# Attention over a dense adjacency: which engine forms the low half of the probabilities, and which engine flips the adjacency bytes

## The chip, the core and the metric

One core of a Trainium2 chip runs the whole program. The metric is the device time of one execution in microseconds (us). Five engines work side by side, each with its own instruction stream: TensorE (PE, matrix products; PEld is its weight load), VectorE (DVE), ScalarE (ACT), GpSimd (POOL) and SyncE (SP, which here only issues DMAs). They wait for one another through semaphores that finished instructions count up.

## What is computed

There are 4096 nodes with 256 features each, and a boolean 4096 x 4096 adjacency. The first layer is a gather with a small two-stage network; the change doesn't touch it. The second layer is masked attention:

```
h = relu(layernorm(x))
q = h @ Wq.T;  k = h @ Wk.T;  v = h @ Wv.T
mask = adj.T
scores = where(mask, q @ k.T, -1e30)
attn = where(mask, softmax(scores, axis=1), 0)
x = x + attn @ v
```

## The kernel before

Layer 0 takes the first 540 us or so, layer 1 the rest; only layer 1 is touched. It takes the queries in NC = 8 chunks of CH = 512, and for each chunk the keys in KT = 32 tiles of 128. A step is one key tile k of one chunk c. Operands are split into a high and a low float16 half, so that a product of three float16 matmuls is nearly as exact as float32.

Two chunks are in flight. While the probabilities of chunk c are formed and multiplied with the values, the scores of chunk c+1 are formed for the same k. Each engine has its own program, written out by hand, and its instructions run in that order:

- TensorE, `chunk(c)`, for each k: `scores(c+1, k)` is 6 matmuls (L1273) into one of QK_RING = 2 banks, so it waits until VectorE has masked step k-2. At k = 1 and 7 `t_product` (L1260) prepares chunk c+2. `values(c, k - LAG)` with LAG = 4 is 12 matmuls, from the high half (L1285, L1287) and the low half (L1289) of the probabilities; it waits for `p_lo_done`. At k = 4, 8, 12, 16 it transposes the finished rows of chunk c-1 (L1313) and at k = 6, 10, 14, 18 projects them (L1319). `values(c, 0)` also waits until ScalarE has evacuated the sums of chunk c-1. Near the end of a chunk stand `transpose_max` (L1298) and `spread_max` (L1304), with which the maximum of each query reaches all partitions.
- VectorE, `chunk(c)`: first `shift` for k = 0 and 1, then for each k: `mask(c+1, k)` (L1069, bank and adjacency into `s_all`; every fourth is preceded by `flip`, L1057, that turns four tiles of adjacency bytes into their negation with one xor on words), `shift(c, k + AHEAD)` (L1107, score minus maximum into the ring `p_32`, AHEAD = 2), `running_max(c+1, k)` (L1081; a copy, L1079, at k = 0). At k = 0 follows `sums(c-1)` (L1117, L1119), at k = 3 and 9 `split_t` (L1043), at k = 7, 11, 15, 19 `add_x2` (L1128). The chunk ends with `move_t` (L1050), `maxima` (L1085 to L1093) and `copy_max` (L1100).
- ScalarE, `chunk(c)`, for each k: `exps` is the exponential in place in `p_32` (L1196) and its rounding to float16 `p_hi` (L1202). At k = 0 follows `evacuate(c-1)` (L1210), which waits for `sums`; at k = 2 and 8 `round_t` (L1186, L1191); at k = 5, 9, 13, 17 `copy_ot` (L1217).
- GpSimd: `low(c, k)` (L1028), `p_lo = p_32 - p_hi`, for every step of every chunk. It waits for `p_hi_done` and for the ring slot, that is for `values` of step k-8.
- SyncE: loads of adjacency (L978), four tiles of 128 x 512 bytes each, into two slots; a load waits until the slot before it has been flipped.

Chunk 0 has its masks done ahead, in a loop without probabilities. The last chunk has no scores: it holds only probabilities, values and output. Chunks 1 to 5 run in a hardware loop, chunks 0, 6 and 7 are written out.

## Time and profile before

| | us |
|---|---|
| median of 3 runs | 1298.82 (1297.85 to 1298.91) |
| span of the profiled execution | 1294.8 |
| around the span | 4.0 |
| PE busy | 1153.8 (89%) |
| DVE busy | 1181.1 (91%) |
| ACT busy | 648.0 (50%) |
| POOL busy | 534.3 (41%) |

A row of the timeline gives the start of an instruction, how long it took, its engine and line, what it wrote and read, and in brackets how long the engine had been idle and what ended that. Instructions of one engine overlap a little: the next starts some 0.08 us before the one before it is shown to end, so the distance from start to start is what an instruction costs its engine. Equal neighbours are merged, with their count at the end. Matmuls are pipelined too: a matmul of 512 columns lasts 0.38 us, but the next starts 0.215 us later. A row of the windows gives, after the stretch and its length, busy time and count for PE, PEld, DVE, ACT and POOL, then the granted TensorE clock as a share of full speed, the DMA share and GB/s.

### The profile page before, as it was taken

The page shows a single profiled execution, that of the slowest core. Times are in us where ns is not written, and L with a number is a line of the kernel's source. Part 1 is how long each engine was busy: PE and PEld are TensorE (multiplying, and loading weights), DVE is VectorE, ACT ScalarE, POOL GpSimd, SP SyncE. Part 2 cuts the span into 40 slices and gives each one's busy share as a digit, 9 for nine tenths or more (in the row PEclk, how much of TensorE's full clock was granted, in tenths as well). Part 3 has the DMA queues.
Part 4 walks back from the last instruction along what each step waited for, and adds up shares of the span by engine and source line. Part 5 has one row for each costly group of instructions (what it writes and reads, how often), then busy time and mean ns, then how long its engine had stood idle before and what let it go on. Part 6 is the DMA issues. An engine that isn't in the chain of part 4 may idle for free.

```text
span 1294.8 us, 20924 instructions
## 1 busy us (share of the span) xinstructions
PE 1153.8 (89%) x6801; PEld 702.2 (54%) x6801; DVE 1181.1 (91%) x1701; ACT 648.0 (50%) x903; POOL 534.3 (41%) x419
## 2 busy tenths in 40 slices
PE   0668697987979899979999999999999999989988
PEld 0324253533535355436666666666666656656776
DVE  8998989999999973999999989989989989999894
ACT  5755452636355322225555555555555555455495
POOL 5424433527253320014444434434434434444386
PEclk9979898989989899999999999999999999999999
DMA  9965261634525020210000200100100100100101
GB/s 227 226 172 131 82 138 57 162 79 115 134 93 129 33 62 28 66 49 25 26 26 20 61 19 24 57 16 24 57 16 24 57 16 24 57 25 17 42 1 49
DMA packets 86366, 86.32 MB, mean 67 GB/s; under 512 B 3873, under 2 KB 78898, under 8 KB 86322
## 3 DMA queue, kind: packets, MB, share of 16 engines
q1 hardware_dynamic: 86322, 85.75, 25.3%
q8 instruction: 25, 0.41, 0.1%
q14 instruction: 19, 0.16, 0.0%
HBM read 68.96 MB, written 12.58 MB: 63 GB/s over the span
## 4 chain that ended last, share of the span: by engine, by line
PE 57%; DVE 23%; issue 13%; ACT 2%; DMA 2%; POOL 2%; DVEq 1%; SPq 0%; POOLq 0%; ACTq 0%
PE banks L1273 18%; PE banks L791 8%; PE banks L1285 7%; PE banks L1289 7%; PE banks L1287 7%; DVE small L558 6%; DVE small L1081 4%; DVE small L510 4%; PE banks L821 3%; PE banks L831 3%; PE banks L1319 2%; POOL small L1028 1%; DVE small L1107 1%; DMA adj_pair<-in_adj 1%; DVE adj_pair L1057 1%
## 5 line engine op out<-in xcount | busy, mean ns | idle before, releaser
L1028 POOL TENSOR_TENSOR small<-small 128x512 f16<-128x512 f32 x256 | 330.7, 1297 | 414.8 <-ACT small L1202 398.0
L1273 PE MATMUL banks<-small,h2t 128*128 128x512 f16 x1536 | 369.7, 380 | 19.9 <-DVE big L1069 17.8
L1196 ACT ACTIVATE small<-small,exp_bias,exp_scale 128x512 f32<-128x512 f32 x256 | 207.5, 811 | 266.8 <-DVE small L1107 266.8
L791 PE MATMUL banks<-small,big 128*128 128x512 f16 x1024 | 259.1, 409 | 64.0 <-DVE small L558 62.0
L1285 PE MATMUL banks<-v_hi,small 128*128 128x257 f16 x1024 | 280.7, 274 | 4.2 <-ACT rows_c L1210 3.6
L1289 PE MATMUL banks<-v_hi,small 128*128 128x257 f16 x1024 | 280.4, 274 | 0.0
L1287 PE MATMUL banks<-v_lo,small 128*128 128x256 f16 x1024 | 280.0, 273 | 0.0
L1081 DVE TENSOR_TENSOR small<-small,big 128x512 f32<-128x512 f32 x248 | 269.3, 1086 | 0.5
L1273 PEld LDWEIGHTS banks<-small,h2t 128*128 128x128 f16 x1536 | 147.9, 98 | 169.7 <-DVE big L1069 31.7
L1107 DVE TENSOR_TENSOR small<-big,small 128x512 f32<-128x512 f32 x256 | 230.3, 910 | 3.1 <-DVE small L1100 3.0
L558 DVE SCALAR_TENSOR_TENSOR small<-small,j_col,big 128x512 f16<-128x512 f32 x256 | 209.2, 877 | 16.5 <-ACT small L677 13.5
L791 PEld LDWEIGHTS banks<-small,big 128*128 128x128 f16 x1024 | 101.3, 103 | 213.5 <-DVE small L558 88.8
L1069 DVE SCALAR_TENSOR_TENSOR big<-adj_pair,banks 128x512 f32<-128x512 uint8 x256 | 173.7, 679 | 11.5 <-DVE adj_pair L1057 8.4
L672 ACT ACTIVATE small<-small,half_col 128x2048 int8<-128x2048 f16 x64 | 128.1, 2001 | 83.5 <-DVE small L510 82.3
L1202 ACT ACTIVATE small<-small 128x512 f16<-128x512 f32 x256 | 161.3, 630 | 10.9
L510 DVE TENSOR_TENSOR_SCAN small<-adj_pair 128x2048 f16<-128x2048 uint8 x32 | 146.2, 4573 | 4.6 <-DMA adj_pair<-in_adj 3.5
L1285 PEld LDWEIGHTS banks<-v_hi,small 128*128 128x128 f16 x1024 | 100.5, 98 | 40.3 <-POOL small L1028 7.6
L1287 PEld LDWEIGHTS banks<-v_lo,small 128*128 128x128 f16 x1024 | 100.6, 98 | 33.9 <-issue 0.3
L1289 PEld LDWEIGHTS banks<-v_hi,small 128*128 128x128 f16 x1024 | 100.5, 98 | 12.9
L423 POOL TENSOR_TENSOR rows_a<-rows_a,b_b 128x256 f32<-128x256 f32 x32 | 39.6, 1266 | 90.5 <-DMA rows_a<-in_x 90.5
L402 POOL TENSOR_TENSOR pool_pad<-sixteen 128x1 f32<-128x1 f32 x32 | 45.5, 1422 | 67.9 <-DVE small L551 57.2
L408 POOL TENSOR_TENSOR fill_need<-sixteen,small 128x1 f32<-128x1 f32 x32 | 21.8, 683 | 97.0 <-DVE small L510 96.1
(126 smaller groups left out, 887.6 us busy)
## 6 DMA issues: line engine op xcount, KB each, us to landing
adj_pair<-in_adj SPq DMA_DIRECT2D x32, 512.0 KB, 3.5
big<-in_adj SPq DMA_DIRECT2D x32, 512.0 KB, 9.2
adj_pair<-in_adj SPq DMA_DIRECT2D x64, 256.0 KB, 2.7
h2t<-in_x SPq DMA_DIRECT2D x8, 512.0 KB, 10.0
h_scratch<-big SPq DMA_DIRECT2D x8, 512.0 KB, 7.3
small<-h_scratch SPq DMA_DIRECT2D x8, 512.0 KB, 11.8
rows_a<-in_x SPq DMA_DIRECT2D x8, 512.0 KB, 4.7
x_scratch<-rows_b SPq DMA_DIRECT2D x8, 512.0 KB, 3.2
```

Source lines behind the costliest of these rows:

```text
L510: nc.vector.tensor_tensor_scan(cum[:, t % 2, :], pairs[:, :, 0], pairs[:, :, 1], 0.0, ALU.add, ALU.add).then_inc(scanned, 1)
L558: nc.vector.scalar_tensor_tensor(st[:, k % ST_RING, :], thr_b[:, :], j_col[:, k:k + 1], adj_t[:, k // 4, :, k % 4], ALU.is_ge, ALU.mult)\
L791: last = nc.tensor.matmul(res_ps[:, h, :], h_j[:, k, s, h * P:(h + 1) * P], st[:, k % ST_RING, :], start=(k == 0 and s == 0), stop=False)
L1028: nc.gpsimd.tensor_tensor(p_lo[:, slot, :], p_32[:, slot, :], p_hi[:, slot, :], ALU.subtract)\
L1069: nc.vector.scalar_tensor_tensor(s_all[:, k, :], not_adj[:, k // KL % 2, k % KL, :], NEG, qk_ps[k % QK_RING][:, :], ALU.mult, ALU.add).the ...
L1081: nc.vector.tensor_tensor(s_max[:, :], s_max[:, :], s_all[:, k, :], ALU.max).then_inc(maxed, 1)
L1107: nc.vector.tensor_tensor(p_32[:, k % X_RING, :], s_all[:, k, :], max_b[:, :], ALU.subtract)\
L1196: nc.scalar.activation(p_32[:, slot, :], p_32[:, slot, :], ACT.Exp, bias=exp_bias[:, :], scale=exp_scale[:, :])\
L1273: last = nc.tensor.matmul(qk_ps[k % QK_RING][:, :], h2t[:, h, s, k * P:(k + 1) * P], t_q[:, h, u, :], start=(n == 0), stop=(n == 5))
L1285: nc.tensor.matmul(pv_ps[t][:, 0:D + 1], p_hi[:, slot, q], v_hi[:, k, 0:D + 1], start=(k == 0), stop=False)
L1287: nc.tensor.matmul(pv_ps[t][:, 0:D], p_hi[:, slot, q], v_lo[:, k, :], start=False, stop=False, skip_group_check=True)
L1289: last = nc.tensor.matmul(pv_ps[t][:, 0:D + 1], p_lo[:, slot, q], v_hi[:, k, 0:D + 1], start=False, stop=(k == KT - 1))
```

## The change

VectorE forms the low half: `low` moves from GpSimd's program into VectorE's, behind `running_max` of each step and ahead of `sums`, `split_t` and `add_x2`. GpSimd is left with one memset in layer 1. The negation of the adjacency bytes moves from VectorE to ScalarE for chunks 1 to 7, as a copy with scale -1 and bias 1, one for four tiles: `flip(c+1, n)` for n = 1 to 7 behind `exps` of step 4n-3 and `flip(c+2, 0)` behind step 29; `flip(1, 0)` stands ahead of chunk 0. For chunk 0 VectorE still does it, with a semaphore of its own, and SyncE's loads wait on the one or the other.

```diff
--- before.py
+++ after.py
@@ -953,6 +953,7 @@
 
     adj_loaded = [sem(f"adj_loaded{i}") for i in range(2)]
     bias_set = sem("bias_set")
+    first_flipped = sem("first_flipped")
     flipped, qk_done, masked, maxed = sem("flipped"), sem("qk_done"), sem("masked"), sem("maxed")
     t_done, t_rounded, t_split, t_copied, t_moved = sem("t_done"), sem("t_rounded"), sem("t_split"), sem("t_copied"), sem("t_moved")
     max_tr, max_red, max_dg, max_bc, max_ready = sem("max_tr"), sem("max_red"), sem("max_dg"), sem("max_bc"), sem("max_ready")
@@ -962,6 +963,8 @@
 
     LOADS = KT // KL
     T_AT = [1, 7]
+    FLIP_AT = [4 * n - 3 for n in range(1, LOADS)]
+    NEXT_FLIP_AT = 29
     TR_AT = [4, 8, 12, 16]
     PROJ_AT = [6, 10, 14, 18]
     LAST_TR_AT = [4, 11, 18, 25]
@@ -973,8 +976,11 @@
     def sync(sp, finish):
         def load_adj(c, n, slot):
 
-            if not (is0(c) and is0(n, 1)):
-                sp.wait_ge(flipped, c * LOADS + n - 1)
+            if isinstance(c, int) and (c == 0 or c == 1 and n < 2):
+                if c == 1 or n >= 2:
+                    sp.wait_ge(first_flipped, c * LOADS + n - 1)
+            else:
+                sp.wait_ge(flipped, (c - 1) * LOADS + n - 1)
             sp.dma_start(adj_m[:, slot, :, :], adj[bass.ds(n * (KL * P), KL * P), bass.ds(c * CH, CH)]
                          .rearrange("(k p) q -> p k q", p=P)).then_inc(adj_loaded[slot], 16)
 
@@ -1003,7 +1009,8 @@
             if n == 3:
                 values_stored()
         load_x2(0)
-        load_chunk(1)
+        for n in range(LOADS):
+            load_adj(1, n, n % 2)
         with sp.Fori(2, NC) as c:
             load_chunk(c)
             store(c - 2)
@@ -1019,21 +1026,6 @@
     def pool(pool):
         nc.gpsimd.memset(exp_bias[:, :], math.log(P_SCALE)).then_inc(bias_set, 1)
 
-        def low(c, k):
-
-            slot = k % X_RING
-            pool.wait_ge(p_hi_done, KT * c + k + 1)
-            if not (is0(c) and k < X_RING):
-                pool.wait_ge(pv_done, KT * c + k - X_RING + 1)
-            nc.gpsimd.tensor_tensor(p_lo[:, slot, :], p_32[:, slot, :], p_hi[:, slot, :], ALU.subtract)\
-                .then_inc(p_lo_done, 1)
-
-        for k in range(KT):
-            low(0, k)
-        with pool.Fori(1, NC) as c:
-            for k in range(KT):
-                low(c, k)
-
     def vector(dve, finish):
         rs_seq = Chain(dve, rs_chain, 1)
 
@@ -1057,12 +1049,15 @@
             nc.vector.tensor_single_scalar(
                 not_adj[:, n % 2, :, :].rearrange("p k q -> p (k q)").bitcast(U32),
                 adj_m[:, n % 2, :, :].rearrange("p k q -> p (k q)").bitcast(U32),
-                0x01010101, ALU.bitwise_xor).then_inc(flipped, 1)
+                0x01010101, ALU.bitwise_xor).then_inc(first_flipped, 1)
 
         def mask(c, k):
             if k % KL == 0:
-                flip(c, k // KL)
-                dve.wait_ge(flipped, LOADS * c + k // KL + 1)
+                if is0(c):
+                    flip(c, k // KL)
+                    dve.wait_ge(first_flipped, k // KL + 1)
+                else:
+                    dve.wait_ge(flipped, LOADS * (c - 1) + k // KL + 1)
             if not is0(c):
                 dve.wait_ge(shifted, KT * (c - 1) + k + 1)
             dve.wait_ge(qk_done, KT * c + k + 1)
@@ -1107,6 +1102,15 @@
             nc.vector.tensor_tensor(p_32[:, k % X_RING, :], s_all[:, k, :], max_b[:, :], ALU.subtract)\
                 .then_inc(shifted, 1)
 
+        def low(c, k):
+
+            slot = k % X_RING
+            dve.wait_ge(p_hi_done, KT * c + k + 1)
+            if not (is0(c) and k < X_RING):
+                dve.wait_ge(pv_done, KT * c + k - X_RING + 1)
+            nc.vector.tensor_tensor(p_lo[:, slot, :], p_32[:, slot, :], p_hi[:, slot, :], ALU.subtract)\
+                .then_inc(p_lo_done, 1)
+
         def sums(c):
 
             dve.wait_ge(pv_done, KT * (c + 1))
@@ -1139,6 +1143,7 @@
                     shift(c, k + AHEAD)
                 if more:
                     running_max(c + 1, k)
+                low(c, k)
                 if not first and k == 0:
                     sums(c - 1)
                 if more2 and k - 2 in T_AT:
@@ -1202,6 +1207,13 @@
             nc.scalar.activation(p_hi[:, slot, :], p_32[:, slot, :], ACT.Copy)\
                 .then_inc(p_hi_done, 1)
 
+        def flip(c, n):
+
+            act.wait_ge(adj_loaded[n % 2], 16 * (LOADS // 2 * c + n // 2 + 1))
+            act.wait_ge(masked, KT * c + KL * (n - 1))
+            nc.scalar.activation(not_adj[:, n % 2, :, :], adj_m[:, n % 2, :, :], ACT.Copy, bias=1.0, scale=-1.0)\
+                .then_inc(flipped, 1)
+
         def evacuate(c):
             act.wait_ge(rs_ready, c + 1)
             if not is0(c):
@@ -1221,6 +1233,10 @@
             tr_at = TR_AT if more else LAST_TR_AT
             for k in range(KT):
                 exps(c, k)
+                if more and k in FLIP_AT:
+                    flip(c + 1, FLIP_AT.index(k) + 1)
+                if more2 and k == NEXT_FLIP_AT:
+                    flip(c + 2, 0)
                 if not first and k == 0:
                     evacuate(c - 1)
                 if more2 and k - 1 in T_AT:
@@ -1238,6 +1254,7 @@
         ln2_rows()
         copy_h2t()
         act.wait_ge(bias_set, 1)
+        flip(1, 0)
         chunk(0, first=True)
         with act.Fori(1, NC - 2) as c:
             chunk(c)
```

## Rows read from the trace of the kernel before

**Rows 1.** The page: busy times, then the chain that ended last, by engine.

```profile
PE 1153.8 (89%) x6801; PEld 702.2 (54%) x6801; DVE 1181.1 (91%) x1701; ACT 648.0 (50%) x903; POOL 534.3 (41%) x419
PE 57%; DVE 23%; issue 13%; ACT 2%; DMA 2%; POOL 2%; DVEq 1%; SPq 0%; POOLq 0%; ACTq 0%
```

**Rows 2.** Windows, one pass of the loop, chunk 4 (columns as explained above).

```profile
946.00:1040.00 94.00, 91.39 (x616) 60.95 (x614) 90.02 (x123) 50.88 (x76) 40.02 (x32) 1.00 0.11 33
```

**Rows 3.** Timeline, the middle of chunk 3: VectorE, GpSimd, two batches of scores.

```profile
908.58 0.68 DVE L1107 TENSOR_TENSOR small<-big,small 128x512 f32<-128x512 f32 x1
909.18 1.64 DVE L1081 TENSOR_TENSOR small<-small,big 128x512 f32<-128x512 f32 x1
...
909.05 1.23 POOL L1028 TENSOR_TENSOR small<-small 128x512 f16<-128x512 f32 x1 [2.13 <-ACT small L1202]
...
908.94 1.46 PE L1273 MATMUL banks<-small,h2t 128*128 128x512 f16 x6
911.55 0.81 PE L1273 MATMUL banks<-small,h2t 128*128 128x512 f16 x3
```

**Rows 4.** Timeline, the start of chunk 3: VectorE, then ScalarE, then TensorE.

```profile
850.56 0.69 DVE L1100 COPY small<-banks 128x512 f32<-128x512 f32 x1 [1.73 <-PE banks L1304]
851.87 1.29 DVE L1107 TENSOR_TENSOR small<-big,small 128x512 f32<-128x512 f32 x2 [0.61 <-DVE small L1100]
...
856.77 0.69 DVE L1069 SCALAR_TENSOR_TENSOR big<-adj_pair,banks 128x512 f32<-128x512 uint8 x1
...
856.89 1.57 ACT L1210 ACTIVATE rows_c<-banks,r_sum 128x256 f32<-128x256 f32 x4 [2.74 <-DVE r_sum L1119]
858.33 0.83 ACT L1196 ACTIVATE small<-small,exp_bias,exp_scale 128x512 f32<-128x512 f32 x1
...
857.52 1.47 PE L1273 MATMUL banks<-small,h2t 128*128 128x512 f16 x6 [0.50 <-DVE big L1069]
859.32 1.47 PE L1273 MATMUL banks<-small,h2t 128*128 128x512 f16 x6 [0.33 <-DVE big L1069]
866.49 0.82 PE L1273 MATMUL banks<-small,h2t 128*128 128x512 f16 x3 [1.56 <-DVE big L1069]
876.87 0.41 PE L1313 MATMUL banks<-ident,rows_c 128*128 128x128 f32 x2 [0.21 <-DVE rows_b L1128]
```

**Rows 5.** Groups of instructions by form: count, busy us, mean ns, idle before.

```profile
L1043 DVE TENSOR_TENSOR small<-small 128x512 f16<-128x512 f32 x16 | 10.9, 680 | 16.7 <-ACT small L1191 16.7
L1202 ACT ACTIVATE small<-small 128x512 f16<-128x512 f32 x256 | 161.3, 630 | 10.9
L729 ACT ACTIVATE big<-h2t 128x1024 f16<-128x1024 f32 x8 | 8.5, 1057 | 0.3
L672 ACT ACTIVATE small<-small,half_col 128x2048 int8<-128x2048 f16 x64 | 128.1, 2001 | 83.5 <-DVE small L510 82.3
```

**Rows 6.** Chunk 0: its late scores on the timeline, and a window.

```profile
573.57 0.81 ACT L1196 ACTIVATE small<-small,exp_bias,exp_scale 128x512 f32<-128x512 f32 x1
586.36 0.82 PE L1273 MATMUL banks<-small,h2t 128*128 128x512 f16 x3 [0.24 <-DVE big L1069]
...
578.00:584.00 6.00, 4.96 (x22) 2.63 (x23) 6.00 (x8) 5.01 (x8) 4.29 (x4) 0.72 0.01 3
```

**Rows 7.** Timeline, TensorE's waits in chunk 1 (first row) and chunk 6.

```profile
675.66 0.60 PE L1273 MATMUL banks<-small,h2t 128*128 128x512 f16 x2 [0.55 <-DVE big L1069]
...
1150.73 1.47 PE L1273 MATMUL banks<-small,h2t 128*128 128x512 f16 x6 [0.74 <-DVE big L1069]
1161.06 0.41 PE L1313 MATMUL banks<-ident,rows_c 128*128 128x128 f32 x2 [1.46 <-DVE rows_b L1128]
```

**Rows 8.** Timeline, the last chunk: first values, GpSimd's stream, VectorE behind the last values.

```profile
1234.73 0.37 PE L1285 MATMUL banks<-v_hi,small 128*128 128x257 f16 x1 [3.57 <-ACT rows_c L1210]
...
1236.11 45.97 POOL L1028 TENSOR_TENSOR small<-small 128x512 f16<-128x512 f32 x31 [1.52 <-ACT small L1202]
...
1285.54 0.35 DVE L1117 TENSOR_SCALAR r_sum<-banks 128x1 f32<-128x1 f32 x4 [6.17 <-PE banks L1289]
```

## The prediction, made before the changed kernel ran

> **What bounds the kernel now.** I read the page's busy times first. VectorE and TensorE are busy to almost the same share, 91% and 89%, and the chain that ended last runs mostly over TensorE (57%), with 23% on VectorE [rows 1]. Such shares don't say which engine sets the pace, so I went to one pass of the loop and its timeline.
>
> In the middle of a chunk a step's batch of scores starts at 908.94 and the next at 911.55: 2.61 us a step, with no idle time in front of either [rows 3]. That is TensorE's own work: 6 matmuls of scores (1.29 us) and 12 of values (1.31 us). VectorE keeps up, but only just, because GpSimd holds it up. A `shift` takes 0.68 us and its successor starts 0.60 us after it (908.58, 909.18). The `running_max` at 909.18 takes 1.64 us, since GpSimd's `low` has run since 909.05 [rows 3]. So in the middle of a chunk TensorE is the bound, and VectorE's stretched instructions are hidden.
>
> The Trainium skill (SBUF — State Buffer, SBUF: two separate sides) says the same of these rows: VectorE with two SBUF inputs and GpSimd exclude each other for a whole instruction. Taken alone, it would promise some 1.0 us for each stretched instruction; by the rows above that is worth nothing where TensorE paces.
>
> TensorE waits for VectorE only at the start of a chunk. In one pass it is busy 91.4 of 94 us [rows 2]. Its waits at the start of chunk 3 end at 857.52, 859.32 and 866.49 (scores, for the mask) and at 876.87 (transpose, for `add_x2`), with 0.50, 0.33, 1.56 and 0.21 us shown [rows 4]. Counted from start to start they are 0.66, 0.51, 1.72 and 0.37: 3.3 us. The four passes at 760, 856, 951 and 1046 are alike to 0.05 us. So all that can be won in the loop is 3.3 us a pass, and the question is what the start of a chunk looks like afterwards.
>
> **The change, part by part.** *VectorE in the middle.* `low` has the form of `split_t`, float32 minus float16 into float16, at 0.68 us [rows 5] and 0.60 from start to start. The step becomes four instructions of 0.60, 2.40 us, below TensorE's 2.61. Bounds for `low`: 0.60 below, and 1.64, the stretched row, above; I take 0.60 because the one thing that stretched the rows is gone. The extras of a chunk (two `split_t`, four `add_x2` of 0.41) stand against larger extras of TensorE. The flips leave, 0.42 us each if undisturbed. Sum in the middle: 0.
>
> *ScalarE.* A flip is a copy of 2048 elements. No copy of bytes is in the trace. Copies of 512 and 1024 elements take 0.63 and 1.06 us [rows 5], so 2048 take 1.06 + 2 x 0.43 = 1.9, and 1.8 from start to start; bounds are 1.06 below and the 2.00 of the 2048-element sign [rows 5] above. ScalarE then has 32 x 1.44 + 8 x 1.8 + 5 = 66 us of work in a pass of 95. In the middle a flip delays `exps` of the next step, but `low` asks for it over 8 us after its `shift`, and flip with two such steps takes under 5. It costs nothing there. Each flip is ready three steps before its mask. Loads are asked for as before, one slot ahead, and have some 8 steps.
>
> *The start of a chunk.* Here TensorE has no values for four steps and could take a step in 1.29 us, and VectorE sets the pace; `low` now waits there on ScalarE, and behind it on VectorE are `sums` and the next `mask`. I follow chunk 3 from `copy_max` at 850.56 [rows 4]:
> - The two shifts start at 851.87 as before. No flip stands ahead of the mask (0.63 us saved), and the first copy isn't stretched (1.38 becomes 0.42). `low` of step 0 adds 0.60. The second mask starts at 855.8 in place of 856.77, and its scores at once at 856.86 in place of 857.52: 0.66 won.
> - ScalarE's evacuation starts at 855.9 in place of 856.89, the next `exps` at 857.35 in place of 858.33, and its rounding ends at 858.9. VectorE, which has been waiting, does `low` of step 1 at 859.0 and the mask of step 2 from 859.6 to 860.3. Scores 4 start at 860.35, not 859.32: TensorE has waited 2.2 us.
> - ScalarE: the flip, 858.8 to 860.65, then `exps` of step 2, rounded by 862.2, so `low` at 862.3, mask 3 by 863.6. TensorE, after scores 4, values 0 and a transpose (863.15), waits 0.45.
> - ScalarE: `round_t` 1.15 us, `exps` of step 3, rounded by 864.8; `low` 864.9, `split_t` 865.5, mask 4 by 866.8. Scores 6 start at 866.85, after a wait of 0.6.
> - Before they started at 866.49, and 0.37 was lost later at 876.87. After, `add_x2` is in time. 866.85 against 866.86: nothing won or lost.
> So one stall is traded for another of the same 3.3 us, in which VectorE waits for ScalarE rather than for GpSimd.
>
> *The other passes*, in the same way. Chunk 1 had smaller waits before, 0.55 us [rows 7] where chunk 3 has 1.56, so it loses 0.5. Chunks 2 to 5: 0 each (-0.2 together). Chunk 0 has no evacuation; from its first exponential at 573.57 the count of the same instructions puts mask 4's end at 584.2, and scores 6 started at 586.36 [rows 6]: -2.1. Chunk 6 has no `round_t` or `split_t`: scores 6 start 1151.35 in place of 1150.73, but the 1.62 us before the transpose at 1161.06 go [rows 7]: -1.0.
>
> *The last chunk.* GpSimd's stream sets the pace, 45.97 us for 31 [rows 8], 1.48 each. TensorE needs 1.31 a step, and 1.08 for each of four transposes with projection. After, ScalarE paces with 1.37, and `low` no longer trails it. But `sums` now stands behind `low` of step 0: the first values start 1.1 us later, 1235.8 in place of 1234.73. From step 1, ready at 1237.8, TensorE has 31 x 1.31 + 4.3 = 45 us and a little for a clock that is low there: values end at 1283.3, where `sums` stood at 1285.54 [rows 8]. -2.1, and the 9.3 us behind that stay.
>
> Sum: 0.5 - 0.2 - 2.1 - 1.0 - 2.1 = -4.9. Against it I set 0.6 for the clock at one of the starts (below): -4.3. The profiled span of 1294.8 becomes 1290.5. The 4.0 around it stay, and the span with them is 1298.8, the median to 0.1: 1294.5.
>
> **The rivals.** *Only the loop counts (no change).* The gains of the ends are the ones I have counted least closely. If the last chunk stays bound by TensorE, which starts 1.1 us later and colder, and chunk 0 wins only 1, the sum is +0.5 - 0.2 - 1.0 - 1.0 - 0.5 = -2.2, with the clock about -1.5: 1297.3. For it: the last chunk's TensorE was already near its own pace. Against: 1.48 is plainly more than 1.37.
>
> *The clock falls at the starts (slower).* TensorE's longest wait in a pass grows from 1.7 us to 2.2. In chunk 0 a wait of 2.1 us with shorter ones around it was followed by a fall from 2.4 to 1.2 GHz: the granted clock from 578 to 584 is 0.72 [rows 6], which is 0.28 x 6 = 1.7 us of full clock lost, while the loop, with waits up to 1.7 us, kept 1.00 [rows 2]. If each of the six starts had that and none of it fell into the waits behind, it were +10 and the sum +5.3: 1304.1. It decides from about three starts of six on. The Trainium skill (TensorE: Matmul & The Clock Gate, The HAM clock gate) has the clock fall after idleness and in step with nothing in the program. By it some starts may be hit and others not, and executions may differ.
>
> *VectorE becomes the bound (slower).* If `low` or the waits in front of it cost over 0.81 us from start to start, the step passes 2.61, and each 0.1 us above costs 28 x 7 x 0.1 = 20 us. At 0.9: 1314. Against: `shift`, with as many waits, has 0.60.
>
> *The release is worth more.* If ScalarE's flip is at its lower bound and the waits at the start shrink by 0.8 us, seven starts give 5 more: 1289.5.
>
> **How the numbers follow.** The forecast, 1294.5, has 0.50; its own range is 1292 to 1296.5. No change 0.27, the clock 0.12, VectorE as the bound 0.05, more gain 0.06. A measurement of this kernel can tell 0.2% (2.6 us) from none, so faster means under 1296.2. Faster: nearly all of the forecast's half, and the larger gain, 0.54. Within: 0.31. Slower, over 1301.4: 0.15. The range of 8 in 10 leaves out the ends of both slow cases and the larger gain: 1291 to 1301.5.
>
> **What would show it right or wrong.** In the profile after, in the middle of a chunk: VectorE's four instructions at 0.60 spacing with idle time in front of the mask, waiting for TensorE, and batches of scores 2.61 us apart. At the start of a chunk: `low` waiting for L1202, one wait of TensorE of 2.2 us and two of about 0.5. Flips on ScalarE of 1.9 us. A pass of 95.2 us as before. A last chunk about 2 us shorter. I am wrong if the pass is over 0.5 us shorter or longer, if the granted clock in the loop is under 1.00, or if `low` is over 0.7 us.

## The result, and the profile after

The changed kernel is slower. Its median is 1308.98 us (1307.4 to 1310.4), beside 1298.87 us for the kernel before: a ratio of 1.0083, 95% interval 1.0065 to 1.0101. That is 10.1 us more, where I had forecast 4.3 less, and it lies outside the range of 1291.0 to 1301.5.

The page after, section 1 (the line that answers to [rows 1]), then its instruction queue from section 3 (packets, MB, share):

```profile
PE 1155.7 (88%) x6801; PEld 706.7 (54%) x6801; DVE 1143.3 (87%) x1901; ACT 739.9 (57%) x959; POOL 202.7 (16%) x163
...
q14 instruction: 40, 0.33, 0.1%
```

The same queue in the page of before:

```profile
q14 instruction: 19, 0.16, 0.0%
```

VectorE is busy 38 us less than before, TensorE 2 us more, and ScalarE, which took the flips, 92 us more but only 57% of the span. Still the profiled span is 12.7 us longer (1307.5 for 1294.8). So the time went into waiting. The instruction queue, over which instructions are fetched, moved 40 packets rather than 19, some 8 KB each.

The groups after, by form (count, busy us, mean ns, idle before), for the operations that the change touches, and then one row of the waits (us in all, times, longest):

```profile
L1111 DVE TENSOR_TENSOR small<-small 128x512 f16<-128x512 f32 x256 | 175.2, 684 | 19.3 <-ACT small L1207 17.4
L1102 DVE TENSOR_TENSOR small<-big,small 128x512 f32<-128x512 f32 x256 | 174.2, 683 | 13.4 <-issue 12.7 <-DVE small L1095 0.6
L1076 DVE TENSOR_TENSOR small<-small,big 128x512 f32<-128x512 f32 x248 | 170.9, 689 | 0.5
L1214 ACT ACTIVATE adj_pair<-adj_pair 128x2048 uint8<-128x2048 uint8 x56 | 106.0, 1894 | 19.4 <-DVE big L1064 19.4
...
DVE small L1102 <- issue: 12.7, 4, 3.3
```

The parts that I had priced are there at their prices: `low` (now L1111) 0.684 us, the flip on ScalarE (L1214) 1.894 us, `running_max` (L1076) no longer stretched (689 ns). What I hadn't priced is in the second and the last row. Ahead of `shift` (L1102) VectorE is idle 12.7 us in all, in only 4 places, "<- issue": it waits for no other engine.

Where these four places are, the timeline shows at the start of chunk 3 (VectorE, then TensorE's waits), the stretch of [rows 4]:

```profile
851.90 0.69 DVE L1095 COPY small<-banks 128x512 f32<-128x512 f32 x1 [1.72 <-PE banks L1321]
855.78 1.29 DVE L1102 TENSOR_TENSOR small<-big,small 128x512 f32<-128x512 f32 x2 [3.19 <-issue]
856.99 0.68 DVE L1064 SCALAR_TENSOR_TENSOR big<-adj_pair,banks 128x512 f32<-128x512 uint8 x1
...
857.73 1.47 PE L1290 MATMUL banks<-small,h2t 128*128 128x512 f16 x6 [0.66 <-DVE big L1064]
860.44 1.47 PE L1290 MATMUL banks<-small,h2t 128*128 128x512 f16 x6 [1.24 <-DVE big L1064]
864.19 1.47 PE L1290 MATMUL banks<-small,h2t 128*128 128x512 f16 x6 [2.28 <-DVE big L1064]
867.44 1.47 PE L1290 MATMUL banks<-small,h2t 128*128 128x512 f16 x6 [0.24 <-DVE big L1064]
870.63 1.47 PE L1290 MATMUL banks<-small,h2t 128*128 128x512 f16 x6 [0.41 <-DVE big L1064]
873.66 1.13 PE L1336 MATMUL banks<-wvt,small 128*128 128x256 f32 x4 [0.25 <-ACT small L1229]
```

Between `copy_max` and the first `shift` lies the end of one pass of the hardware loop: here VectorE's program jumps back. Before, it was idle 0.61 us there [rows 4]; after, 3.19. Four jumps, at the starts of chunks 2 to 5, four waits. TensorE feels each as the waits of 0.66 and 1.24, and then comes the wait that I had worked out, 2.28.

In one such gap, from 851.5 to 856.0, this is all that the DMA queues of the kernel after moved:

```profile
q14 instruction: 1, 0.01, 0.7%
```

At the other three jumps it is the same, one such packet in the gap. And the gap isn't the only place. From the first of these jumps to the end of the loop's last pass, 753.8 to 1147.0, the queue moved this:

```profile
q14 instruction: 20, 0.16, 0.1%
```

That is five packets in each of the four passes behind a jump. Before, the same four passes (748 to 1138) have none.

The middle of a chunk is as forecast (timeline after, chunk 3):

```profile
870.49 0.69 DVE L1102 TENSOR_TENSOR small<-big,small 128x512 f32<-128x512 f32 x1
871.10 0.68 DVE L1076 TENSOR_TENSOR small<-small,big 128x512 f32<-128x512 f32 x1
871.70 0.68 DVE L1111 TENSOR_TENSOR small<-small 128x512 f16<-128x512 f32 x1
872.30 0.68 DVE L1064 SCALAR_TENSOR_TENSOR big<-adj_pair,banks 128x512 f32<-128x512 uint8 x1
...
871.45 1.89 ACT L1214 ACTIVATE adj_pair<-adj_pair 128x2048 uint8<-128x2048 uint8 x1
873.25 0.36 ACT L1229 ACTIVATE small<-banks 128x256 f32<-128x256 f32 x1
```

VectorE's instructions follow one another at 0.60. The last two rows show one thing more: `copy_ot` (L1229) stands behind a flip, and for it the projection at 873.66 waited.

The distance from one `copy_max` to the next gives the length of each chunk. The profiles compared below are in the table too; each number is a difference of two starts in the timeline, the last one of the span's end and a start, in us:

| | c0 | c1 | c2 | c3 | c4 | c5 | c6 | c7 to the end |
|---|---|---|---|---|---|---|---|---|
| before | 90.27 | 94.31 | 95.20 | 95.20 | 95.20 | 95.20 | 93.73 | 64.9 |
| after | 87.31 | 95.58 | 98.12 | 98.05 | 97.98 | 98.36 | 94.33 | 66.9 |
| e1_written_out | 87.31 | 95.69 | 95.67 | 95.69 | 95.67 | 95.68 | 93.60 | 65.3 |
| e3_flips_only | 89.13 | 97.63 | 95.94 | 95.94 | 95.94 | 97.63 | 93.46 | 66.2 |
| e6_flip1_early | 87.32 | 94.06 | 95.74 | 95.74 | 95.73 | 95.74 | 94.39 | 66.9 |
| e8_arranged | 87.31 | 93.47 | 93.46 | 93.47 | 93.46 | 93.47 | 92.11 | 65.1 |
| e9_flips_arranged | 88.76 | 93.64 | 93.65 | 93.64 | 93.64 | 93.64 | 92.70 | 64.6 |

Chunks 2 to 5 are 2.8 to 3.2 us longer after: 11.7 of the 12.7 us. What the other chunks lost and won nearly cancels.

### The profile page after: what moved, and what is told of

Read it like the earlier page. It is cut to its first block, busy times and chain, and to the rows that moved or that the text cites. A ratio compares the mean times of both kernels' runs of the same rounds, so it can differ in the third digit from the quotient of the medians.

```text
span 1307.5 us, 20656 instructions
## 1 busy us (share of the span) xinstructions
PE 1155.7 (88%) x6801; PEld 706.7 (54%) x6801; DVE 1143.3 (87%) x1901; ACT 739.9 (57%) x959; POOL 202.7 (16%) x163
## 4 chain that ended last, share of the span: by engine, by line
PE 62%; DVE 19%; issue 10%; ACT 5%; DMA 3%; DVEq 1%; POOL 0%; ACTq 0%; SPq 0%; POOLq 0%
PE banks L1290 20%; PE banks L791 8%; PE banks L1302 8%; PE banks L1304 8%; PE banks L1306 8%; DVE small L558 6%; DVE small L510 5%; DMA adj_pair<-in_adj 2%; PE banks L1336 2%; ACT small L1201 2%; PE banks L821 2%; PE banks L831 2%; DVE small L1076 1%; PE banks L1277 1%; ACT adj_pair L1214 1%
## 5 line engine op out<-in xcount | busy, mean ns | idle before, releaser
L791 PE MATMUL banks<-small,big 128*128 128x512 f16 x1024 | 255.9, 405 | 66.2 <-DVE small L558 64.4
L558 DVE SCALAR_TENSOR_TENSOR small<-small,j_col,big 128x512 f16<-128x512 f32 x256 | 209.6, 879 | 14.5 <-ACT small L677 11.5
L1111 DVE TENSOR_TENSOR small<-small 128x512 f16<-128x512 f32 x256 | 175.2, 684 | 19.3 <-ACT small L1207 17.4
L1102 DVE TENSOR_TENSOR small<-big,small 128x512 f32<-128x512 f32 x256 | 174.2, 683 | 13.4 <-issue 12.7
L1076 DVE TENSOR_TENSOR small<-small,big 128x512 f32<-128x512 f32 x248 | 170.9, 689 | 0.5
L1207 ACT ACTIVATE small<-small 128x512 f16<-128x512 f32 x256 | 161.3, 630 | 10.9
L1214 ACT ACTIVATE adj_pair<-adj_pair 128x2048 uint8<-128x2048 uint8 x56 | 106.0, 1894 | 19.4 <-DVE big L1064 19.4
L403 POOL CAST fill_na<-adj_pair 128x16 f16<-128x16 uint8 x32 | 59.9, 1872 | 0.0
L821 PE MATMUL banks<-small 128*128 128x512 f32 x128 | 57.0, 598 | 0.0
```

Of the source, the lines that this page charges most:

```text
L558: nc.vector.scalar_tensor_tensor(st[:, k % ST_RING, :], thr_b[:, :], j_col[:, k:k + 1], adj_t[:, k // 4, :, k % 4], ALU.is_ge, ALU.mult)\
L791: last = nc.tensor.matmul(res_ps[:, h, :], h_j[:, k, s, h * P:(h + 1) * P], st[:, k % ST_RING, :], start=(k == 0 and s == 0), stop=False)
L1076: nc.vector.tensor_tensor(s_max[:, :], s_max[:, :], s_all[:, k, :], ALU.max).then_inc(maxed, 1)
L1102: nc.vector.tensor_tensor(p_32[:, k % X_RING, :], s_all[:, k, :], max_b[:, :], ALU.subtract)\
L1111: nc.vector.tensor_tensor(p_lo[:, slot, :], p_32[:, slot, :], p_hi[:, slot, :], ALU.subtract)\
```

## The experiments

My theory after the first look: the wait belongs to the jump back of VectorE's loop, and it comes from the length of the loop's body. The compiled program holds 295 VectorE instructions in one pass before, waits that stand by themselves among them, and 339 after (32 `low` and their waits, less the flips and theirs). The rivals: the new order of work makes the wait, or the whole loss is in the waits for ScalarE and the clock.

### The loop written out

```diff
--- after.py
+++ e1_written_out.py
-        with dve.Fori(1, NC - 2) as c:
+        for c in range(1, NC - 2):
             chunk(c)
```

> The changed kernel with one edit: VectorE's loop over chunks 1 to 5 of layer 1 is written out, so that its program has no jump back there. Computes the reference in full. Theory A (the jump back to a longer loop body makes VectorE wait for its own instructions, 3.2 us behind copy_max in four passes): the idle time of some 3.2 us ahead of the first shift goes, passes fall from 98.1 to about 95.2 us, the time from 1309 to about 1298. Rival B (the waits of low for ScalarE at the start of a chunk are what costs, and the 3.2 us are hidden by TensorE's slack): passes stay near 98, the time stays near 1309.

Measured: 1298.05 us, ratio to before 1.0003 (0.9992 to 1.0014). VectorE at the start of chunk 3, and TensorE's waits in that chunk:

```profile
849.88 0.69 DVE L1095 COPY small<-banks 128x512 f32<-128x512 f32 x1 [1.65 <-PE banks L1321]
850.61 1.29 DVE L1102 TENSOR_TENSOR small<-big,small 128x512 f32<-128x512 f32 x2
...
859.81 1.47 PE L1290 MATMUL banks<-small,h2t 128*128 128x512 f16 x6 [2.17 <-DVE big L1064]
863.05 1.47 PE L1290 MATMUL banks<-small,h2t 128*128 128x512 f16 x6 [0.24 <-DVE big L1064]
866.25 1.47 PE L1290 MATMUL banks<-small,h2t 128*128 128x512 f16 x6 [0.41 <-DVE big L1064]
869.28 1.13 PE L1336 MATMUL banks<-wvt,small 128*128 128x256 f32 x4 [0.25 <-ACT small L1229]
```

The same instructions in the same order, without a jump: the idle time is gone (and with it the 0.61 of before), chunks 2 to 5 are 2.45, 2.36, 2.31 and 2.68 us shorter than after, 9.8 in all, and the two ratios to before differ by 0.0080, some 10.4 us. The slowdown is the jump's. Fetching by itself isn't: written out, the program moves more instruction packets than before (29 in the run, 19 before, and two in chunk 3), and VectorE waits for none of them. What remains is no gain, and that I had forecast wrongly as well.

### The body shorter, and the old kernel's body longer

e2 keeps the loop and all the work, and drops two waits of VectorE that others imply (`low` has already waited for `p_hi_done`, and a rounding of ScalarE for `pv_done`). The body is then 275 long.

```diff
--- after.py
+++ e2_fewer_waits.py
                 dve.wait_ge(p_lo_done, KT * c + k - X_RING + 1)
-                dve.wait_ge(p_hi_done, KT * c + k - X_RING + 1)
...
             dve.wait_ge(p_hi_done, KT * c + k + 1)
-            if not (is0(c) and k < X_RING):
-                dve.wait_ge(pv_done, KT * c + k - X_RING + 1)
```

> The changed kernel with two waits taken out of VectorE's program that other waits already imply (shift's on p_hi_done, low's on pv_done). Its loop body falls from 339 to 275 instructions of its stream (before: 295). Computes the reference in full. Theory A with the body's length as the cause: the 3.2 us go, 98.1 us a pass become about 95, the time about 1298. If the place of the body in the stream counts rather than its length, the wait may stay. Rival B: no change, 1309.

Measured: 1298.63 us, ratio 1.0005 (0.9995 to 1.0014); 0.55 us ahead of the first `shift`; 18 instruction packets, none of them in the loop's last four passes. The shorter body is as good as no jump.

e5 goes the other way: the kernel before, with `low` and flips where they were, and a body of 339 by waits that are met long before (31 instructions in the compiled program) and by 13 small memsets of a column of `max_col` that nobody reads then.

```diff
--- before.py
+++ e5_padded_before.py
         def shift(c, k):
+            if not isinstance(c, int) and k >= AHEAD:
+                dve.wait_ge(exped, KT * c + k - 7)
+                dve.wait_ge(pv_done, KT * c + k - 10)
+                dve.wait_ge(qk_done, KT * c + k - 7)
...
                     running_max(c + 1, k)
+                if not isinstance(c, int) and 12 <= k < 25:
+                    nc.vector.memset(max_col[:, 0:1], 0.0)
```

> The kernel before, with VectorE's loop body in layer 1 lengthened from 295 to 339 instructions, as long as in the changed kernel: 31 by waits that are always met already, and 13 by memsets of one column of max_col, which is dead there. Computes the reference in full. Theory A, by length alone: VectorE waits some 3 us behind copy_max in four passes, a pass grows from 95.2 to about 98, the time to about 1310. Rival B, or a cause in the place of the body: about 1299 to 1301 (13 memsets of 0.06 us in the middle of a chunk are hidden).

Measured: 1308.41 us, ratio 1.0084 (1.0067 to 1.0101), which is the changed kernel's ratio. Its timeline at the start of chunk 3, and its instruction queue in the page:

```profile
852.49 0.69 DVE L1100 COPY small<-banks 128x512 f32<-128x512 f32 x1 [1.72 <-PE banks L1310]
856.26 1.29 DVE L1111 TENSOR_TENSOR small<-big,small 128x512 f32<-128x512 f32 x2 [3.07 <-issue]
...
q14 instruction: 39, 0.32, 0.1%
```

So neither `low` nor the flips are needed for the loss: 44 idle instructions in the old kernel make a wait of 3.07 us at the same place, with five packets a pass as after, and 20 more in the run.

Three more kernels pad the body of before with 8, 20 and 32 memsets, to find where it begins:

```diff
--- before.py
+++ e10_body_303.py
+                if not isinstance(c, int) and 12 <= k < 20:
+                    nc.vector.memset(max_col[:, 0:1], 0.0)
--- before.py
+++ e11_body_315.py
+                if not isinstance(c, int) and 6 <= k < 26:
+                    nc.vector.memset(max_col[:, 0:1], 0.0)
--- before.py
+++ e12_body_327.py
+                if not isinstance(c, int) and 8 <= k < 14:
+                    nc.vector.memset(max_col[:, 1 + k % 3:2 + k % 3], 0.0)
...
+                if not isinstance(c, int) and k < 26:
+                    nc.vector.memset(max_col[:, 0:1], 0.0)
```

> The kernel before with 8 memsets of one dead column of max_col in VectorE's loop body of layer 1: 303 instructions of the stream instead of 295. If the wait at the jump back grows with the body's length from here on, the idle time ahead of the first shift in four passes is 0.7 to 1.5 us in place of 0.61; if there is a step, 0.6 or about 3.2. The time: 1299, or up to 1310 with the full wait.

> As e10_body_303 with 20 memsets: 315 instructions. If the wait grows with length, it lies between e10's and the 3.2 us of 339 instructions, about 1.5 to 2.5; if there is a step, 0.6 or about 3.2.

> The kernel before with 32 small memsets of VectorE's unused columns of max_col in its loop body, 327 instructions in all, between the 315 that cost nothing and the 339 that cost 10.5 us. If the wait at the jump back sets in as a step below 327, the idle time ahead of the first shift of a pass is 3.1 to 3.3 us in four passes, the time about 1308 us and the instruction packets 39 or 40. If it sets in above 327: 0.3 to 0.6 us, about 1297.5, and 19 packets. If it grows with the length from 315 on, rather than in a step: some 1.9 us a jump and about 1303.

Measured: 1297.33 us (ratio 0.9996, 0.9985 to 1.0007), 1296.96 (0.9994, 0.9983 to 1.0004) and 1298.36 (1.0006, 0.9996 to 1.0016), each with 19 instruction packets. The longest of the three at the start of chunk 3:

```profile
852.11 0.69 DVE L1100 COPY small<-banks 128x512 f32<-128x512 f32 x1 [1.72 <-PE banks L1308]
853.41 1.29 DVE L1107 TENSOR_TENSOR small<-big,small 128x512 f32<-128x512 f32 x2 [0.61 <-DVE small L1100]
```

At 327 the idle time is still 0.61, as at 295, no packet is moved in the loop's last four passes, and chunks 2 to 5 are 95.3 us long: 32 memsets cost 0.1 us a chunk. At 339 it is 3.1 to 3.3. So it doesn't grow with the length; it sets in between 327 and 339 instructions, as a step, in this program. These kernels, e5 and before have the same program ahead of the loop, so among them only the length changes. Whether another place of the body in the instruction stream would shift the step was not tried.

### Each half of the change alone

e4 moves `low` alone, and leaves the flips on VectorE; one implied wait is dropped in `shift` and one in `low`, so that the body has 295 instructions and the jump costs nothing. e3 moves the flips alone, and leaves `low` on GpSimd.

```diff
--- before.py
+++ e4_low_fewer_waits.py
-        for k in range(KT):
-            low(0, k)
-        with pool.Fori(1, NC) as c:
-            for k in range(KT):
-                low(c, k)
...
                 dve.wait_ge(p_lo_done, KT * c + k - X_RING + 1)
-                dve.wait_ge(p_hi_done, KT * c + k - X_RING + 1)
...
                     running_max(c + 1, k)
+                low(c, k)
--- after.py
+++ e3_flips_only.py
                     running_max(c + 1, k)
-                low(c, k)
...
+        for k in range(KT):
+            low(0, k)
+        with pool.Fori(1, NC) as c:
+            for k in range(KT):
+                low(c, k)
```

> The other half of the change alone: VectorE forms the low half and also keeps the flips; ScalarE is as before. The two implied waits are taken out, so that VectorE's loop body has 295 instructions, as many as before, and the jump back should cost nothing. Computes the reference in full. If ScalarE's flips are what cost in the changed kernel beside the jump (theory C), this is faster than e2_fewer_waits by about 0.5 us a pass: 1295 or less. If the place of low between ScalarE's rounding and the next mask is enough (theory D), a pass stays at 95.2 to 95.7 and the time at 1298.

> Half of the change alone: ScalarE flips the adjacency for chunks 1 to 7, GpSimd keeps low. VectorE's body is 275 instructions long, so theory A expects no wait behind copy_max. VectorE is relieved at the start of a chunk of the 0.42 us flip and of the 1.41 us flip that GpSimd stretched, and never waits for ScalarE's rounding there. Expected waits of TensorE at the start: 1 to 1.5 us in place of 3.3, a pass of 93 us, the time 1285 to 1290, faster than before. If the flip on ScalarE (1.9 us) is itself what holds up a start of a chunk (rival C), values wait for low instead and the time is 1299 or more.

Measured: `low` alone 1298.96 us, ratio 1.001 (1.0001 to 1.002), with 0.55 us at the jump. TensorE's one long wait at the start of a chunk is 2.29 us there, the clock fell behind it in four of the loop's five chunks and at the start of chunk 6, and the one chunk without a fall lasts 95.16 us, the next-shortest 95.89. The flips alone 1302.84, ratio 1.0034 (1.0023 to 1.0045): slower, without any wait at the jump (0.61 us, as before), where I had expected 1285 to 1290. TensorE's first two waits in chunk 3, its third as it stands in chunk 5 (2.30 us in chunk 3 too), and the window behind that:

```profile
860.69 1.47 PE L1295 MATMUL banks<-small,h2t 128*128 128x512 f16 x6 [0.33 <-DVE big L1079]
867.03 1.25 PE L1295 MATMUL banks<-small,h2t 128*128 128x512 f16 x5 [0.73 <-DVE big L1079]
...
1063.99 1.13 PE L1341 MATMUL banks<-wvt,small 128*128 128x256 f32 x4 [2.30 <-ACT small L1234]
...
1065.00:1071.00 6.00, 6.00 (x28) 2.95 (x27) 4.13 (x6) 4.58 (x8) 4.15 (x3) 0.72 0.15 44
```

The scores hardly wait; the projection waits 2.30 us for `copy_ot` (L1234), which stands behind the flip of step 5 on ScalarE. The granted clock in the window is 0.72, TensorE having waited 2.30 us just before, and two chunks with such a fall last 97.63 us rather than 95.94: one fall costs 1.7 us where nothing behind it waits anyway. In the other three chunks of the loop the same wait was followed by none.

### Putting the order right

Both waits for ScalarE can be avoided by order alone. e6 is e2 with `flip(c, 1)` one chunk earlier, behind step 31, so that no flip stands in the start of a chunk. e7 is e2 with `low` last in its step, behind `sums`, `split_t` and `add_x2`. e8 has both, and the flips behind `copy_ot`. e9 has the order of e8 for the flips, but `low` on GpSimd.

```diff
--- e2_fewer_waits.py
+++ e8_arranged.py
-    FLIP_AT = [4 * n - 3 for n in range(1, LOADS)]
-    NEXT_FLIP_AT = 29
+    FLIP_AT = [4 * n - 3 for n in range(2, LOADS)]
+    NEXT_FLIP_AT = [29, 31]
...
                     running_max(c + 1, k)
-                low(c, k)
                 if not first and k == 0:
                     sums(c - 1)
...
+                low(c, k)
...
                 exps(c, k)
-                if more and k in FLIP_AT:
-                    flip(c + 1, FLIP_AT.index(k) + 1)
-                if more2 and k == NEXT_FLIP_AT:
-                    flip(c + 2, 0)
...
+                if more and k in FLIP_AT:
+                    flip(c + 1, FLIP_AT.index(k) + 2)
+                if more2 and k in NEXT_FLIP_AT:
+                    flip(c + 2, NEXT_FLIP_AT.index(k))
...
         flip(1, 0)
+        flip(1, 1)
```

> e2_fewer_waits with one edit: ScalarE flips load 1 of the next chunk behind step 31, where it is idle, and not behind step 1. Theory C (at the start of a chunk ScalarE's chain of evacuation, exponentials and this flip paces VectorE's low and so the masks): the waits of TensorE ahead of scores 5 and 6 (0.24 and 0.41 us) go, that ahead of scores 4 (2.17) stays, a pass falls by 0.8 to 1.0 us to about 94.7, the time to about 1293. If the flip doesn't pace the start: 1298.

> e2_fewer_waits with one edit: low stands last in each step of VectorE, behind sums, split_t and add_x2. Computes the reference in full. If sums behind low was a term by itself, TensorE's wait ahead of scores 4 falls from 2.2 to about 1.6 us, the last chunk is 1 to 1.5 us shorter, and the time is 1293 to 1295 (e2: 1298.6). If e8's gain came only from flip 1 and the clock, it stays at 1298.

> e6_flip1_early with two more edits: low stands last in each step of VectorE, behind sums, split_t and add_x2, and the flips stand behind copy_ot on ScalarE. Computes the reference in full. If sums behind low is a term of its own (0.6 us a chunk start, and in the last chunk the wait of the transpose for add_x2, 1.0 us), it is 4 to 6 us faster than e6: a pass of about 94.0, the time about 1288. If not, it equals e6.

> e3_flips_only (GpSimd keeps low) with flip 1 behind step 31 and the flips behind copy_ot. In e3 TensorE waited 2.30 us a pass ahead of the first projection for ScalarE's copy_ot, which stands behind a flip. Theory C: that wait and part of the 0.33 and 0.73 at the start go, a pass falls from 95.9 to about 93.4 us, the time to about 1286, faster than the kernel before. If GpSimd's low is what holds the start there, the wait moves to the values and the time stays above 1295.

Measured: e6 1296.63 us, ratio 0.9985 (0.9973 to 0.9996); e7 1291.48, 0.9949 (0.9933 to 0.9966); e8 1284.35, 0.9889 (0.9873 to 0.9906); e9 1287.27, 0.9919 (0.9902 to 0.9935). e9 came out about as expected, e7 and e8 won more than I had expected, and e6 less (I had 1293).

e6 shows the clock at its dearest (timeline and window at the start of chunk 3):

```profile
856.06 2.25 PE L1288 MATMUL banks<-small,h2t 128*128 128x512 f16 x6 [2.06 <-DVE big L1064]
...
856.00:862.00 6.00, 5.94 (x28) 3.32 (x29) 6.00 (x12) 5.64 (x10) 0.00 (x0) 0.72 0.00 0
```

Six scores take 2.25 us in place of 1.47. Chunk 1, without the fall, lasts 94.06 us, chunks 2 to 5, with it, 95.74. In e2 these chunks last 95.58 and the clock falls in none: the earlier flip wins 1.5 us a chunk, and in this execution the clock took it back. e8 at the same place:

```profile
853.32 0.69 DVE L1108 TENSOR_TENSOR small<-small 128x512 f16<-128x512 f32 x1 [0.78 <-ACT small L1204]
...
854.67 1.47 PE L1288 MATMUL banks<-small,h2t 128*128 128x512 f16 x6 [1.46 <-DVE big L1064]
```

With `sums` ahead of `low`, ScalarE starts its evacuation earlier, TensorE's one wait shrinks to 1.46 us, no fall of the clock follows, and a chunk lasts 93.47 us in place of 95.20. Of the 2.3 us a chunk by which e8 beats e6, 1.7 are the fall that it doesn't have, and 0.6 the order. e8 beats both kernels, by 14.1 us and 24.6. e9 has nearly all of it: what pays is moving the flips to ScalarE in the right order. Taking `low` from GpSimd as well is worth 2.9 us by these medians, and the two intervals just touch.

## Why the prediction was wrong

**The step that failed** is the first of "The start of a chunk": "The two shifts start at 851.87 as before." I took the gap of 0.61 us [rows 4] over unchanged, since nothing in it was touched, and counted only what instructions take. But in that gap VectorE's loop jumps back, and I had let its body grow from 295 to 339 instructions. The real start was 3.88 us behind `copy_max`, not 1.31, so the gap is 2.6 us longer than I had it. Against e1, which has no gap at all, each of the four chunks is 2.3 to 2.7 us longer, 9.8 us in all, which is nearly the whole of the 10.1. e1, e2 and e5 show it from three sides. None of my rivals has it: all of them are about waits between engines and the clock. "VectorE becomes the bound" ends near the measured time, at 1314 (its own price, 0.09 above 0.81, gives 1312), but by another way, and it didn't happen: `low` costs 0.60 from start to start.

The Trainium skill (Runtime: NRT & Kernel Launch, Instruction fetch mechanics) has this mechanism: a taken branch to a target outside the pages held on the chip forces a DMA fetch of the target page before execution goes on. I didn't weigh it. The traces agree: one packet of the instruction queue in each gap after and in e5, none in those of before and of e12. The page gives no price for it; here the gap is 2.5 to 2.7 us longer. By its figures an engine holds two blocks of 256 instructions; a body of 327 without the wait and one of 339 with it are both longer than one block and shorter than two, so the length by itself doesn't give the step. An estimate from these figures: if the loop starts some 175 to 185 instructions into a block, a body of 327 ends in the next block and one of 339 in the one after. Where the loop starts was not measured, so this stays open.

**The middle of a chunk: right.** Four instructions at 0.60, `low` 0.684 us (0.68 said), flips 1.894 (1.9 said), nothing won or lost.

**The start of a chunk, on ScalarE: right in its main wait, short in sum.** e1 shows it without the jump: 2.17, 0.24 and 0.41 us, where I had 2.2, 0.45 and 0.6. But a chunk lasts 95.67, not 95.2. I had not followed `copy_ot`, which the change puts behind a flip: the projection's 0.25 us at 869.28 is that, and in e3 the same place costs 2.30. So chunks 2 to 5 cost +1.9 together (-0.2 said), and chunk 1 +1.4 (+0.5 said). Of chunk 1's 1.4, some 0.6 belong to the one execution of before that I read: its wait of 0.55 us [rows 7] is 1.55 in e5 and e10 to e12, whose chunk 1 lasts 94.9 to 95.0 us, for 94.31.

**Chunk 0: more than said.** 87.31 for 90.27, -3.0 (-2.1 said). I counted from the first exponential at 573.57 [rows 6], 2.79 us behind `copy_max`. In front of it stood a load of ScalarE's table for the exponential, and `flip(1, 0)` ahead of chunk 0 drew that load forward into ScalarE's idle time. The rows are before's load, then after's load, first exponential and mask 4:

```profile
572.28 1.28 ACT L1196 ACT_TABLE_LOAD   x1 [32.34 <-DVE small L1107]
...
561.41 1.28 ACT L1201 ACT_TABLE_LOAD   x1
572.34 0.81 ACT L1201 ACTIVATE small<-small,exp_bias,exp_scale 128x512 f32<-128x512 f32 x1 [9.64 <-DVE small L1102]
582.77 0.68 DVE L1064 SCALAR_TENSOR_TENSOR big<-adj_pair,banks 128x512 f32<-128x512 uint8 x1
```

The exponentials start 1.45 us behind `copy_max`, VectorE never waits for their rounding, and mask 4 ends 12.6 us behind `copy_max`, where I had 13.4: this is the missing 0.9. In e4, where no flip stands on ScalarE, the load is on the path again (at 570.71), and VectorE's first `low` waits 0.28 us for ScalarE, although a flip of 0.45 us on VectorE has filled part of that time. The two make some 0.8 us with the overlap of instructions, which fits. It is an estimate; no run has the change without the early load. The clock, which fell at 578 before [rows 6] and not after, is no part of it. In e5, whose chunk 0 has the same instructions as before's, it didn't fall either, and the chunk lasts 90.27 all the same: what TensorE saves it waits at the next scores, 1.92 us in place of 0.24. The window is after's, the row e5's:

```profile
578.00:584.00 6.00, 5.89 (x39) 3.71 (x40) 6.00 (x12) 5.87 (x10) 0.00 (x0) 1.00 0.16 46
...
585.20 1.47 PE L1279 MATMUL banks<-small,h2t 128*128 128x512 f16 x6 [1.92 <-DVE big L1069]
```

**Chunk 6: -0.1 in e1 (-1.0 said).** The wait before the transpose shrinks from 1.46 us to 0.36, nearly as said, but the scores wait 0.90 and 2.23 us.

**The last chunk: the term that was mis-sized most**, -2.1 said and +0.4 in e1. The first values start where I put them, 5.87 us behind `copy_max` for 4.84. The rest isn't given back. Timeline after, then windows over the first values (after, before, e7):

```profile
1246.49 0.37 PE L1302 MATMUL banks<-v_hi,small 128*128 128x257 f16 x1 [4.59 <-ACT rows_c L1222]
1261.49 0.41 PE L1330 MATMUL banks<-ident,rows_c 128*128 128x128 f32 x2 [0.77 <-DVE rows_b L1132]
1296.60 0.35 DVE L1121 TENSOR_SCALAR r_sum<-banks 128x1 f32<-128x1 f32 x4 [5.74 <-PE banks L1306]
...
1243.00:1253.00 10.00, 6.51 (x38) 4.99 (x39) 7.00 (x16) 8.61 (x15) 0.00 (x0) 0.66 0.00 0
1233.00:1243.00 10.00, 8.20 (x59) 6.46 (x60) 10.00 (x9) 9.79 (x18) 8.36 (x6) 0.83 0.00 1
1229.00:1239.00 10.00, 9.27 (x70) 7.76 (x71) 7.54 (x13) 9.78 (x17) 0.00 (x0) 0.83 0.01 2
```

`add_x2` (L1132) now stands behind `low`, and a transpose waits 0.77 us for it. And the values begin at 1.2 GHz for twice as long as before: 0.34 x 10 = 3.4 us of full clock are lost in the window after, and in e1 too, 1.7 before. From `copy_max` to the `sums` behind the last values it is 55.98 us, 55.65 before. In e7, with `low` last, it is 54.20, 1.45 us less than before; this is the release that I counted on, in part. But the order and the clock aren't separated in it, since e7 lost only 1.7 us at the start, as before did.

Behind these `sums` the change touches nothing. Still the last chunk's end takes 10.9 us after, for 9.3 before. The clock fell there after and not before:

```profile
1298.00:1304.00 6.00, 5.43 (x21) 4.17 (x20) 0.85 (x2) 2.08 (x7) 0.00 (x0) 0.72 0.06 22
...
1287.00:1293.00 6.00, 4.64 (x24) 3.50 (x22) 1.70 (x4) 2.03 (x6) 0.00 (x0) 1.00 0.17 62
```

It fell there in e12 too, whose last chunk is before's, and not in e1. So 1.6 of the 2.0 us in the table's last column is a chance of the two executions.

**The clock: the rival was real, its price too high for this kernel.** After, the granted clock falls at three of the starts (chunks 2, 5 and 6) and not at the others, though the waits ahead are 2.07 to 2.29 us at all of them. The window for chunk 2:

```profile
766.00:772.00 6.00, 6.00 (x28) 3.52 (x29) 5.15 (x9) 5.64 (x10) 0.00 (x0) 0.72 0.15 45
```

The chunks hit in the loop last 98.12 and 98.36 us, the others 98.05 and 97.98, and chunk 6 is 0.7 longer than in e1. So a fall costs 0.1 to 0.7 us here, since small waits stand behind it and take up the rest (in chunk 2 the waits of 0.24, 0.41 and 0.25 us that chunk 3 has are gone), and 1.7 where none does (e3, e6). My 1.7 was the upper bound, and I had it so. In e1 and e2 none of six starts fell, in e6 five (all but chunk 1's). The longest wait is 2.06 us in the loop of e2 and of e6 alike: the length of the wait alone doesn't decide. The Trainium skill's statement that I drew on (TensorE: Matmul & The Clock Gate, The HAM clock gate), that the fall follows idleness and isn't in step with the program, agrees with this.

**The time around the span.** I had 4.0 us around it. In the executions shown since it is 1.8 (1309.33 with a span of 1307.5). By that, the profiled execution of before took 1296.6 us, 2.2 less than its median. The missing fall in its last chunk (1.6) and its short chunk 1 (0.6) would account for that; this is an estimate. So of the 12.7 us between the two spans 2.2 is this, another 0.35 is that the profiled execution after was slower than its median, and 10.1 is left.

Put together without the jump, e1 against before, by the table: -3.0 + 1.4 + 1.9 - 0.1 + 0.4 = +0.6, where I had -4.9: of my gains only chunk 0's was real. The forecast was 14.5 us too low. The jump is 9.8 of that, and these terms are 5.5, less the 0.6 that I had set aside for the clock.

## What to carry to other kernels

An instruction moved into a hardware loop costs not only its time but its place in the loop's body: count the instructions of the body, stand-alone waits included, and look at the engine's idle time "<- issue" at the jump back, and at the packets of the instruction queue in a later pass, before and after. Where it has grown, dropping waits that others imply is the cheapest cure (44 more made 10 us in e5, 64 fewer unmade them in e2). And an operation moved to another engine is to be followed through that engine's whole program: what stands right behind it there, as `copy_ot` and `evacuate` did, decides whether the move pays (e2 to e8, 14 us by order). It can also do good there unasked, as the flip did that drew the table load forward.

## What the runs showed of the hardware

The wait at a jump back of VectorE's loop is a step: 0.55 to 0.62 us with 275 to 327 instructions in the body (before, e2 to e4, e10 to e12), and 3.07 to 3.34 with 339 (after, e5). With 339 the instruction queue moves five packets in each pass behind a jump, one of them in the gap, and 20 to 21 more in the whole run than before. With up to 327 it moves none in these passes. Where between 327 and 339 the step sets in, and whether the place of the loop in the program shifts it, is open; so is whether the packet itself or the restart behind it takes the time.

At the starts of chunks 1 to 6 the clock fell behind waits of TensorE of 2.06 to 2.30 us in some chunks and not in others, of one execution too (e3, e4, e6, after), and in none where the longest was 1.68 or less (before, e5, e7 to e12, and chunk 6 of e3). One fall cost 1.7 us of a chunk where TensorE had no waits to give back, 0.1 to 0.7 where it had, some 1.0 in e4, and nothing in chunk 0 of before. Behind the last values, after a wait of 1.17 us and one of 0.57, it fell in most executions and not in before, e1, e5 and e9.

ScalarE's table load for the exponential took 1.28 us. It stood on the path where the exponential was ScalarE's first work for 32 us (before), and ran 11 us earlier, in idle time, once a flip stood ahead of it (after).
